# Window sums of a graph layer: overlap added in DRAM from GpSimd, not carried through TensorE

## The chip, the cores and the metric

The kernel runs on one core of a Trainium2 chip. The metric is device time in microseconds (us), the median of several runs. One further execution was recorded by the hardware profiler; all rows and durations below are from it.

## The reference

Two graph layers run over 6250 nodes of 64 features and 206250 edges sorted by destination. The first layer is an attention layer over edges, and its result is added to x. The change lies in the second layer:

```
def _L1_gnn_ref(weight, review_feat, attn, cj, ci, prob_w, review_score_w, review_w, src_idx, dst_idx):
    pa = jax.nn.sigmoid(review_feat @ prob_w.T)
    ra = jax.nn.sigmoid(review_feat @ review_score_w.T)
    rf = review_feat @ review_w.T
    m = (weight[src_idx] * pa + rf * (ra * attn[:, None])) * cj[src_idx]
    h = jax.ops.segment_sum(m, dst_idx, num_segments=ci.shape[0])
    return h * ci
...
h = jnp.maximum(_layernorm(x, axis=-1), 0.0)
x = x + _L1_gnn_ref(h, edge_attr_64, edge_weight, node_vec1, node_vec1_n2, ..., src, dst)
```

So for each edge a row of a node table is fetched, scaled by a gate, and summed over all edges with the same destination.

## The kernel before

Edges are cut into 404 blocks (`NB`) of 512 edges, four tiles (`T`) of 128 each. Four blocks make a quad; there are 101 quads (`NQ`). Edges are sorted by destination, so the destinations of one quad lie within a window of 128 consecutive node rows. The program checks that this holds (`fits`) and takes the windowed way; the other way (`Else`) isn't run on these data.

Each engine has a queue of its own and runs the loop `fours(eng, body)`: the first quad and the last are written out, the 99 between are a hardware loop, and in each quad the body is called for m = 0, 1, 2, 3. Engines meet only through semaphores (`wait_ge`, `then_inc`). In the second layer, for block b = 4 * quad + m:

- SP loads source indices, edge features and edge weights (L563 to L565) into one of four buffers, after the gathers and the terms that used that buffer are done.
- GpSimd (POOL) waits for those loads and issues four indirect DMAs (L754), one for each tile, each fetching 128 rows of `src_table` by index. `settle` is a semaphore increment in its queue.
- VectorE (DVE) multiplies the features by the two gate vectors (L1476) and reduces them (L1482), makes a one-hot matrix of each edge's place in the window (L1498, `hot`), and after the sigmoid of ScalarE (ACT, L982) forms the terms: L1504 on the fetched rows, L1507, and L1510 on the features.
- TensorE (PE) multiplies the one-hot matrix by the terms (L1788) and sums a whole quad, 16 such products, in one PSUM bank, 128 rows by 128 columns.
- ACT copies that bank to `window_sum` (L992) once in a quad, at m = 0 of the next one, and itself issues a plain DMA of the 128 rows of 512 bytes to the DRAM tensor `sums1[0]` at the quad's first node (L995). Each copy waits until the write of the quad before has landed (`window_added`).

The windows of two neighbouring quads overlap. The plain write of one quad overwrites rows that the quad before wrote, so what was summed there must be carried on. For that, DVE builds a 128 by 128 shift matrix, `carry_hot`, once in a quad (L1489, `match_carry`), and PE multiplies it by the previous `window_sum` as the first product into the bank (L1786). The shifts come from `carry_at`, which is made once near the program's start, and the same lines check that quads never go backwards.

The first layer sums its quads in another way: POOL issues four accumulating DMAs in a quad (`add_rows`, L670), each of 32 rows of 1044 bytes, among its gathers (L657).

At the end SP reads `sums1[0]` back (L581), PE projects the feature half (L1804, L1810), and the result is written out.

Of the kernel before, what the change touches and what calls it, by code (L numbers as in the profile page):

```python
# [29 lines left out]
ALU = mybir.AluOpType  # L30
# [43 lines left out]
def gnn(nc, x, src, dst, src_rows, dst_rows, dst_all, edge_attr, edge_weight, node_vec, node_vec1, node_vec1_n2,  # L74
        w1, gate_w2, msg_w2, prob_w, score_w, review_w, out):
    ctx = ExitStack()
    with ctx:
        def sb(name, shape, dt=F32):
            return ctx.enter_context(nc.sbuf_tensor(name, shape, dt))
# [122 lines left out]
        carry_hot = parts_flat[0][:, 4 * WT:4 * WT + WIN]  # L202
        carry_at = sb("carry_at", [P, NQ])
        carry_from = beta_scaled[:, 0:NQ - 1]
# [93 lines left out]
        carry_ready = sem("carry_ready")  # L298
        carry_step = sem("carry_step")
# [293 lines left out]
        def _(pool):  # L593
# [163 lines left out]

            def edges1_windows(b, quad, m):

                gather1_windows(b, quad, m)  # L760

            pool.wait_ge(tables, 48)
            with pool.If(fit):
                fours(pool, edges1_windows)
            with pool.Else():
                gather1(0, 0, 0)
                gather1(1, 0, 1)
                blocks(pool, edges1)
                for t in range(T):
                    pool.wait_ge(scattered1[t], 16 * NB)  # L770
                pool.sem_inc(sums1_landed, 1)
                for c in range(NCH):
                    pool.wait_ge(part_in1[c % 2], 64 * (c // 2 + 1))
                    nc.gpsimd.tensor_tensor(parts[c % 2][:, 2, :, 0:W1], parts[c % 2][:, 2, :, 0:W1],
                                            parts[c % 2][:, 3, :, 0:W1], ALU.add).then_inc(part_sum1, 1)

        @block.scalar
        def _(act):
# [208 lines left out]
            def copy_window(quad):  # L987

                first = window_start(act, 4 * quad)
                act.wait_ge(summed1_done, 4 * quad + 4)  # L990
                wait(act, window_added, 16 * quad)
                nc.scalar.activation(window_sum[:, :], ps_beta[0][0:WIN, 0:W1], ACT.Copy).then_inc(window_copied, 1)  # L992
                act.wait_ge(window_copied, quad + 1)
                settle(act)
                act.dma_start(sums1[0][bass.ds(first, WIN), :], window_sum[:, :]).then_inc(window_added, 16)  # L995

            with act.If(fit):
                fours(act, edges1_windows)
                copy_window(NB // 4 - 1)
                act.wait_ge(window_added, 16 * NQ)  # L1000
                act.sem_inc(sums1_landed, 1)
# [13 lines left out]
        def _(dve):  # L1015
# [210 lines left out]
            quad_firsts = ps_sum[:, 0:NB].rearrange("p (w a) -> p w a", a=4)[:, :, 0]  # L1226
            nc.vector.memset(carry_at[:, 0:1], 0.0).then_inc(carry_step, 1)
            nc.vector.tensor_copy(carry_from[:, :], quad_firsts[:, 0:NQ - 1]).then_inc(carry_step, 1)
            dve.wait_ge(carry_step, 2)
            nc.vector.tensor_tensor(carry_at[:, 1:NQ], quad_firsts[:, 1:NQ], carry_from[:, :], ALU.subtract).then_inc(carry_step, 1)  # L1230
# [3 lines left out]
            dve.wait_ge(carry_step, 3)  # L1234
            nc.vector.tensor_reduce(out=reach[:, 7:8], in_=carry_at[:, :], axis=AX.X, op=ALU.min).then_inc(carry_step, 1)
            dve.wait_ge(carry_step, 4)
            dve.wait_ge(fits_step, 5)
            nc.vector.tensor_tensor(reach[:, 2:3], reach[:, 2:3], reach[:, 7:8], ALU.min).then_inc(carry_step, 1)
            nc.vector.tensor_tensor(carry_at[:, :], spare[:, 0:1].broadcast_to([P, NQ]), carry_at[:, :], ALU.subtract).then_inc(carry_step, 1)
            dve.wait_ge(carry_step, 6)  # L1240
            nc.vector.tensor_scalar(carry_at[:, :], carry_at[:, :], float(NP), None, ALU.subtract).then_inc(carry_step, 1)
# [243 lines left out]
            def match_carry(quad):  # L1485

                if not (isinstance(quad, int) and quad == 1):
                    dve.wait_ge(summed1_done, 4 * quad - 3)
                nc.vector.tensor_scalar(carry_hot, columns[:, :], carry_at[:, bass.ds(quad, 1)], None,  # L1489
                                        ALU.is_equal).then_inc(carry_ready, 1)  # L1490

            def edges1_windows(b, quad, m):
                edge_gates(b, quad, m)
                if m == 0 and not first_four(b):
                    match_carry(quad)
# [58 lines left out]
        def _(pe):  # L1554
# [222 lines left out]
            def edges1_windows(b, quad, m):  # L1777
                pe.wait_ge(terms1_step, 4 * b + 4)
                pe.wait_ge(hot_ready, b + 1)
                if m == 0:  # L1780
                    if first_four(b):
                        pe.wait_ge(beta_ready, 2 * NB)
                    else:
                        pe.wait_ge(window_copied, quad)
                        pe.wait_ge(carry_ready, quad)
                        nc.tensor.matmul(ps_beta[0][0:WIN, 0:W1], carry_hot, window_sum[:, :], start=True, stop=False)  # L1786
                for t in range(T):
                    last = nc.tensor.matmul(ps_beta[0][0:WIN, 0:W1], hot[m % 2][:, t, :].bitcast(F32), terms1_windows[m][:, t, :],  # L1788
                                            start=(first_four(b) and b == 0 and t == 0), stop=(m == 3 and t == T - 1))
# [72 lines left out]
```

## Time and profile before

| | before |
|---|---|
| median of 3 runs | 6225.0 us (6224.17 to 6226.13) |
| the profiled execution's own time | 6225.19 us |
| its span, first to last instruction | 6223.4 us |
| busy: DVE / PE / POOL / ACT | 76% / 69% / 60% / 41% of the span |
| second layer's edge loop, about 4000 to 6160 us: busy POOL / DVE / PE / ACT | 1672.9 / 1239.1 / 868.6 / 111.1 us of 2160 |

The shares of the whole span mix a first layer, in which PE and DVE are the busiest, with a second, in which POOL is. The time of POOL in rows is that of descriptor generation for DMAs; the short gaps between two such instructions are listed as idle "issue". PEld is the weight load of PE, an engine name with a q (SPq, ACTq) is its instruction queue.

### The profile page before, as it was taken

Reading aid. Unit: us, or ns where it says so; the run is one execution under the profiler, and the core shown is the slowest. Engines: PE = TensorE matmul, PEld = TensorE weight load, DVE = VectorE, ACT = ScalarE, POOL = GpSimd, SP = SyncE. Lnnn points to the kernel's source line nnn. Section 1 sums busy time; section 2 is a strip of 40 time slices with the busy share of each in tenths; the row PEclk is TensorE's granted clock in tenths of the full one; section 3 lists DMA queues with packets and bytes.
Section 4 is the critical chain, followed back from the end, with each engine's and each line's share of the span. In section 5 each row is a group of like instructions: output and inputs, shape, how many; then the busy total and the mean of one; then the engine's idle time right before and its main releaser. Section 6 shows DMA issues by size and latency. Waiting matters only on the chain.

```text
span 6223.4 us, 118400 instructions
## 1 busy us (share of the span) xinstructions
PE 4290.6 (69%) x24269; PEld 2704.2 (43%) x24269; DVE 4733.0 (76%) x10234; ACT 2536.5 (41%) x6055; POOL 3735.9 (60%) x3698
## 2 busy tenths in 40 slices
PE   3611799999999999999999998144434344443434
PEld 1211455555555555555555554133333333333334
DVE  6988688898888988889888887755555555555554
ACT  1200577777777777777777776000000000000000
POOL 0400466666666666666666665377777777777774
PEclk9955899999999999999999999555555555555555
DMA  8400333333333333333333333222222222222222
GB/s 248 168 0 11 86 79 79 80 78 79 79 78 80 78 81 78 79 80 78 80 79 78 80 78 66 76 53 54 52 53 53 52 53 53 53 53 53 53 52 62
DMA packets 485530, 452.11 MB, mean 73 GB/s; under 512 B 281672, under 2 KB 372041, under 8 KB 483593
## 3 DMA queue, kind: packets, MB, share of 16 engines
q0 software_dynamic: 122816, 174.24, 14.7%
q1 hardware_dynamic: 321118, 246.02, 13.6%
q10 hardware_dynamic: 41552, 31.37, 1.9%
q8 instruction: 14, 0.23, 0.0%
q14 instruction: 30, 0.25, 0.0%
HBM read 363.66 MB, written 87.55 MB: 73 GB/s over the span
## 4 chain that ended last, share of the span: by engine, by line
PE 43%; POOL 19%; issue 15%; DVE 14%; DMA 5%; ACT 3%; SPq 1%; POOLq 0%; DVEq 0%; ACTq 0%
POOL ends L754 10%; POOL work L754 9%; PE ps_hidden L1586 8%; PE ps_beta L1638 8%; PE ps_hidden L1587 7%; PE ps_beta L1646 7%; DVE work L1296 6%; PE ps_alpha L1620 4%; DVE work L1154 3%; PE ps_sum L1657 3%; ACT beta_scaled L854 3%; PE ps_T L1575 3%; DMA ends<-src_table,gather_sb 1%; DMA attn<-in_edge_weight 1%; PE ps_alpha L1629 1%
## 5 line engine op out<-in xcount | busy, mean ns | idle before, releaser
L657 POOL DMA_INDIRECT ends<-split_table,src_sb x808 | 777.8, 963 | 1275.9 <-issue 1269.3
L1788 PE MATMUL ps_beta<-work,equal 128*128 128x128 f32 x3232 | 820.9, 436 | 1035.4 <-DVE work L1510 1035.4
L1788 PEld LDWEIGHTS ps_beta<-work,equal 128*128 128x128 f32 x3232 | 724.1, 329 | 1123.7 <-issue 990.3
L1154 DVE TENSOR_TENSOR work<-work,ps_hidden 128x512 f32<-128x512 f32 x1616 | 1103.7, 683 | 19.5 <-ACT work L802 6.8
L1586 PE MATMUL ps_hidden<-ends_parts,w_high 128*128 128x512 f32 x2424 | 1066.8, 440 | 51.0 <-DVE work L1154 47.5
L754 POOL DMA_INDIRECT work<-src_table,src_sb x808 | 865.9, 1072 | 336.7 <-issue 227.1
L657 POOL DMA_INDIRECT ends<-split_table,gather_sb x808 | 814.4, 1008 | 316.3 <-issue 234.2
L802 ACT ACTIVATE work<-ps_hidden 128x512 f32<-128x512 f32 x1616 | 959.4, 601 | 50.9 <-issue 13.1
L754 POOL DMA_INDIRECT ends<-src_table,gather_sb x808 | 825.4, 1022 | 246.3 <-issue 243.8
L1587 PE MATMUL ps_hidden<-ends_hot,window 128*128 128x512 f32 x2424 | 955.2, 394 | 0.0
L982 ACT ACTIVATE gates<-dots 128x8 f32<-128x8 f32 x404 | 84.2, 208 | 2015.0 <-DVE dots L1482 2015.0
L1638 PE MATMUL ps_beta<-work,msg_w_sb 128*64 128x512 f32 x3232 | 805.8, 608 | 0.4 <-DVE work L1154 0.2
L1159 DVE TENSOR_TENSOR beta<-beta_scaled,ps_beta 128x512 f32<-128x512 f32 x808 | 553.1, 685 | 304.7 <-ACT beta_scaled L854 301.5
L854 ACT ACTIVATE beta_scaled<-ps_beta 128x512 f32<-128x512 f32 x808 | 489.1, 605 | 563.3 <-PE ps_beta L1638 563.3
L1586 PEld LDWEIGHTS ps_hidden<-ends_parts,w_high 128*128 128x128 f32 x2424 | 455.9, 188 | 571.3 <-DVE work L1154 508.0
L802 ACT ACTIVATE scaled<-ps_hidden 128x512 f32<-128x512 f32 x808 | 488.6, 605 | 251.1 <-PE ps_hidden L1587 250.3
L1154 DVE TENSOR_TENSOR work<-scaled,ps_hidden 128x512 f32<-128x512 f32 x808 | 547.8, 678 | 1.8 <-ACT scaled L802 1.8
L1646 PE MATMUL ps_beta<-ident,beta 128*128 128x128 f32 x3232 | 507.6, 280 | 0.8 <-DVE beta L1159 0.7
L1587 PEld LDWEIGHTS ps_hidden<-ends_hot,window 128*128 128x128 f32 x2424 | 458.4, 189 | 55.9
L1646 PEld LDWEIGHTS ps_beta<-ident,beta 128*128 128x128 f32 x3232 | 358.0, 141 | 168.0 <-issue 166.0
L1504 DVE TENSOR_TENSOR work<-work,gates 128x256 f32<-128x256 f32 x202 | 89.8, 445 | 448.3 <-DMA work<-src_table,src_sb 448.3
L1504 DVE TENSOR_TENSOR work<-ends,gates 128x256 f32<-128x256 f32 x202 | 87.6, 434 | 449.6 <-DMA ends<-src_table,gather_sb 449.6
(166 smaller groups left out, 6534.2 us busy)
## 6 DMA issues: line engine op xcount, KB each, us to landing
window<-window_table SPq DMA_DIRECT2D x808, 96.2 KB
dst_rows_sb<-by_src SPq DMA_DIRECT2D x404, 128.0 KB
window_table<-parts SPq DMA_DIRECT2D x50, 770.0 KB, 3.3
ends<-in_edge_attr SPq DMA_DIRECT2D x202, 128.0 KB
key_rows<-in_edge_attr SPq DMA_DIRECT2D x202, 128.0 KB
sums<-key_rows POOLq DMA_DIRECT2D x404, 32.6 KB
sums<-parts ACTq DMA_DIRECT2D x10, 1305.0 KB, 14.9
ends<-split_table,src_sb POOLq DMA_INDIRECT x808
```

The costliest lines, as they stand in the source:

```text
L657: pool.indirect_dma_start(out=ends[m][:, t, :], out_offset=None, in_=split_table, in_offset=bass.IndirectOffsetOnAxis(ap=src_windows[m][:, ...
L754: pool.indirect_dma_start(out=ends1_windows[m][:, t, :], out_offset=None, in_=src_table, in_offset=bass.IndirectOffsetOnAxis(ap=src_window ...
L802: nc.scalar.activation(scaled[k % NL][:, :], ps_hidden[k % NL][:, :], ACT.Copy, scale=SLOPE).then_inc(scaled_ready, 1)
L854: nc.scalar.activation(beta_scaled[:, a * B:(a + 1) * B], ps_beta[a][:, :], ACT.Copy, scale=SLOPE).then_inc(beta_scaled_ready, 1)
L1154: nc.vector.tensor_tensor(hidden[k][:, :], scaled[k % NL][:, :], ps_hidden[k % NL][:, :], ALU.max).then_inc(hidden_ready, 1)
L1159: nc.vector.tensor_tensor(beta_T[a], beta_scaled[:, a * B:(a + 1) * B], ps_beta[a][:, :], ALU.max).then_inc(beta_ready, 1)
L1296: nc.vector.tensor_tensor(o, of[0], of[1], op).then_inc(sort_step, 1)
L1586: nc.tensor.matmul(o, w1_high[:, k * P:(k + 1) * P], ends_parts[j][:, :], start=True, stop=False)
L1587: nc.tensor.matmul(o, window[j][:, k * P:(k + 1) * P], ends_hot[j][:, :], start=False, stop=True).then_inc(hidden_done, 1)
L1638: last = nc.tensor.matmul(ps_beta[a][i * D:(i + 1) * D, :], msg_w2_sb[:, 2 * a + i, :], hidden[2 + 2 * a + i][:, :], start=True, stop=True)
L1646: last = nc.tensor.transpose(ps_beta[a][:, t * P:(t + 1) * P], beta_T[a][:, t * P:(t + 1) * P], ident[:, :])
L1788: last = nc.tensor.matmul(ps_beta[0][0:WIN, 0:W1], hot[m % 2][:, t, :].bitcast(F32), terms1_windows[m][:, t, :], start=(first_four(b) and ...
```

## The change

The overlap is no longer carried. Each quad's sum starts from zero, and the window is added to `sums1[0]` by an accumulating DMA, issued by POOL, between the gathers of m = 2 and those of m = 3 of the following quad. ACT only copies. The shift matrix, its product, the preparation of `carry_at` and the check on its sign are gone. `sums1[0]` is set to zero in the first layer in both kernels.

```diff
-        carry_hot = parts_flat[0][:, 4 * WT:4 * WT + WIN]
-        carry_at = sb("carry_at", [P, NQ])
-        carry_from = beta_scaled[:, 0:NQ - 1]
...
+            def add_window(quad):
+
+                first = window_start(pool, 4 * quad)
+                pool.wait_ge(window_copied, quad + 1)
+                settle(pool)
+                if not (isinstance(quad, int) and quad == 0):
+                    pool.wait_ge(window_added, 16 * quad)
+                    settle(pool)
+                pool.dma_start(sums1[0][bass.ds(first, WIN), :], window_sum[:, :],
+                               accum_op=ALU.add).then_inc(window_added, 16)
+
             def edges1_windows(b, quad, m):
 
                 gather1_windows(b, quad, m)
+                if m == 2 and not first_four(b):
+                    add_window(quad - 1)
 
             with pool.If(fit):
                 fours(pool, edges1_windows)
+                add_window(NB // 4 - 1)
+                pool.wait_ge(window_added, 16 * (NB // 4))
+                pool.sem_inc(sums1_landed, 1)
...
             def copy_window(quad):
 
-                first = window_start(act, 4 * quad)
                 act.wait_ge(summed1_done, 4 * quad + 4)
                 wait(act, window_added, 16 * quad)
                 nc.scalar.activation(window_sum[:, :], ps_beta[0][0:WIN, 0:W1], ACT.Copy).then_inc(window_copied, 1)
-                act.wait_ge(window_copied, quad + 1)
-                settle(act)
-                act.dma_start(sums1[0][bass.ds(first, WIN), :], window_sum[:, :]).then_inc(window_added, 16)
...
                 copy_window(NB // 4 - 1)
-                act.wait_ge(window_added, 16 * NQ)
-                act.sem_inc(sums1_landed, 1)
...
-            quad_firsts = ps_sum[:, 0:NB].rearrange("p (w a) -> p w a", a=4)[:, :, 0]
-            nc.vector.memset(carry_at[:, 0:1], 0.0).then_inc(carry_step, 1)
-            nc.vector.tensor_copy(carry_from[:, :], quad_firsts[:, 0:NQ - 1]).then_inc(carry_step, 1)
-            nc.vector.tensor_tensor(carry_at[:, 1:NQ], quad_firsts[:, 1:NQ], carry_from[:, :], ALU.subtract).then_inc(carry_step, 1)
-            nc.vector.tensor_reduce(out=reach[:, 7:8], in_=carry_at[:, :], axis=AX.X, op=ALU.min).then_inc(carry_step, 1)
-            nc.vector.tensor_tensor(reach[:, 2:3], reach[:, 2:3], reach[:, 7:8], ALU.min).then_inc(carry_step, 1)
-            nc.vector.tensor_tensor(carry_at[:, :], spare[:, 0:1].broadcast_to([P, NQ]), carry_at[:, :], ALU.subtract).then_inc(carry_step, 1)
-            nc.vector.tensor_scalar(carry_at[:, :], carry_at[:, :], float(NP), None, ALU.subtract).then_inc(carry_step, 1)
...
             def edges1_windows(b, quad, m):
                 edge_gates(b, quad, m)
-                if m == 0 and not first_four(b):
-                    match_carry(quad)
...
                         pe.wait_ge(window_copied, quad)
-                        pe.wait_ge(carry_ready, quad)
-                        nc.tensor.matmul(ps_beta[0][0:WIN, 0:W1], carry_hot, window_sum[:, :], start=True, stop=False)
                 for t in range(T):
                     last = nc.tensor.matmul(ps_beta[0][0:WIN, 0:W1], hot[m % 2][:, t, :].bitcast(F32), terms1_windows[m][:, t, :],
-                                            start=(first_four(b) and b == 0 and t == 0), stop=(m == 3 and t == T - 1))
+                                            start=(m == 0 and t == 0), stop=(m == 3 and t == T - 1))
```

## Rows read from the trace of the kernel before

**Rows 1.** Busy time by engine, 4000 to 6160 us, with PE clock, DMA share, GB/s.

```profile
4000.00:6160.00 2160.00, 868.58 (x3400) 755.09 (x3400) 1239.09 (x3698) 111.08 (x500) 1672.89 (x1599) 0.50 0.25 53
```

**Rows 2.** Groups by line, same stretch: count, busy us, mean ns, idle before.

```profile
L754 POOL DMA_INDIRECT work<-src_table,src_sb x800 | 857.8, 1072 | 243.9 <-issue 225.0 <-DMA attn<-in_edge_weight 18.9
L754 POOL DMA_INDIRECT ends<-src_table,gather_sb x806 | 823.5, 1022 | 245.6 <-issue 243.2 <-DMA attn<-in_edge_weight 2.4
...
L1489 DVE TENSOR_SCALAR parts<-columns,carry_at 128x128 f32<-128x128 f32 x100 | 27.6, 276 | 0.0
```

**Rows 3.** Timeline, m = 1's last gather, m = 2's four: start, duration, idle before.

```profile
5001.88 0.95 POOL L754 DMA_INDIRECT work<-src_table,src_sb  x1 [0.30 <-issue]
...
5003.14 0.94 POOL L754 DMA_INDIRECT ends<-src_table,gather_sb  x1 [0.30 <-issue]
5004.30 0.42 DVE L1504 TENSOR_TENSOR work<-work,gates 128x256 f32<-128x256 f32 x1 [2.21 <-DMA work<-src_table,src_sb]
5004.39 1.16 POOL L754 DMA_INDIRECT ends<-src_table,gather_sb  x1 [0.30 <-issue]
...
5005.30 0.75 DVE L1476 TENSOR_TENSOR work<-key_rows,dots_w 128x256 f32<-128x256 f32 x2
...
5005.85 1.02 POOL L754 DMA_INDIRECT ends<-src_table,gather_sb  x1 [0.30 <-issue]
...
5006.62 0.68 DVE L1498 TENSOR_TENSOR equal<-columns,offset 128x512 fp32r<-128x512 f32 x1
...
5007.18 0.95 POOL L754 DMA_INDIRECT ends<-src_table,gather_sb  x1 [0.30 <-issue]
```

**Rows 4.** Timeline at m = 0, shift matrix beside a gather; the last such gather.

```profile
4023.18 0.28 DVE L1489 TENSOR_SCALAR parts<-columns,carry_at 128x128 f32<-128x128 f32 x1
...
4023.37 0.68 DVE L1498 TENSOR_TENSOR equal<-columns,offset 128x512 fp32r<-128x512 f32 x1
4023.40 1.51 POOL L754 DMA_INDIRECT work<-src_table,src_sb  x1 [0.30 <-issue]
...
6100.81 1.51 POOL L754 DMA_INDIRECT work<-src_table,src_sb  x1 [0.30 <-issue]
```

**Rows 5.** Timeline, one-hot matrix beside a gather without the shift matrix.

```profile
5108.21 0.68 DVE L1498 TENSOR_TENSOR equal<-columns,offset 128x512 fp32r<-128x512 f32 x1
...
5108.43 1.28 POOL L754 DMA_INDIRECT work<-src_table,src_sb  x1 [0.30 <-issue]
```

**Rows 6.** Timeline of POOL in the first layer, an accumulating DMA among gathers.

```profile
3003.41 0.95 POOL L657 DMA_INDIRECT ends<-split_table,src_sb  x1 [0.30 <-issue]
3004.36 0.94 POOL L670 DMA_DIRECT2D sums<-key_rows  x1
3005.61 1.05 POOL L657 DMA_INDIRECT ends<-split_table,src_sb  x1 [0.30 <-issue]
```

**Rows 7.** Timeline, end of the first layer: copy, first and last add, read-back.

```profile
3874.27 0.39 ACT L861 ACTIVATE key_rows<-ps_sum 128x261 f32<-128x261 f32 x1 [4.20 <-PE ps_sum L1657]
3875.48 0.76 POOL L670 DMA_DIRECT2D sums<-key_rows  x1 [10.83 <-ACT key_rows L861]
...
3885.42 0.76 POOL L670 DMA_DIRECT2D sums<-key_rows  x1 [2.12 <-DMA sums<-key_rows]
3887.76 0.85 SPq L521 DMA_DIRECT2D parts<-sums  x2
```

**Rows 8.** Timeline of the second layer: a copy, and POOL at m = 2 after it.

```profile
5018.53 0.28 ACT L992 ACTIVATE window_sum<-ps_beta 128x128 f32<-128x128 f32 x1 [0.59 <-PE ps_beta L1788]
...
5024.06 0.95 POOL L754 DMA_INDIRECT ends<-src_table,gather_sb  x1 [0.30 <-issue]
```

**Rows 9.** Timeline, end of the second layer's loop: last copy, read-back.

```profile
6167.15 0.28 ACT L992 ACTIVATE window_sum<-ps_beta 128x128 f32<-128x128 f32 x1 [7.86 <-PE ps_beta L1788]
...
6169.27 0.99 SPq L581 DMA_DIRECT2D parts<-sums  x2
```

**Rows 10.** Timeline of DVE near the start, behind the preparation of the shifts.

```profile
65.95 3.43 DVE L1246 TENSOR_TENSOR table_sb<-centered,parts 128x3136 f32<-128x3136 f32 x1 [10.02 <-DMA col_table<-table_sb]
```

More of the change, by code:

```diff
@@ L297, in gnn @@
         window_added = sem("window_added")
-        carry_ready = sem("carry_ready")
-        carry_step = sem("carry_step")
         sums1_landed = sem("sums1_landed")
@@ L1225, in _ @@
                                     .broadcast_to([P, NB // 4, 4 * T]), ALU.subtract).then_inc(fits_step, 1)
-            quad_firsts = ps_sum[:, 0:NB].rearrange("p (w a) -> p w a", a=4)[:, :, 0]
-            nc.vector.memset(carry_at[:, 0:1], 0.0).then_inc(carry_step, 1)
-            nc.vector.tensor_copy(carry_from[:, :], quad_firsts[:, 0:NQ - 1]).then_inc(carry_step, 1)
-            dve.wait_ge(carry_step, 2)
-            nc.vector.tensor_tensor(carry_at[:, 1:NQ], quad_firsts[:, 1:NQ], carry_from[:, :], ALU.subtract).then_inc(carry_step, 1)
             dve.wait_ge(fits_step, 3)
@@ L1233, in _ @@
             nc.vector.tensor_reduce(out=reach[:, 2:3], in_=offset[:, :], axis=AX.X, op=ALU.min).then_inc(fits_step, 1)
-            dve.wait_ge(carry_step, 3)
-            nc.vector.tensor_reduce(out=reach[:, 7:8], in_=carry_at[:, :], axis=AX.X, op=ALU.min).then_inc(carry_step, 1)
-            dve.wait_ge(carry_step, 4)
-            dve.wait_ge(fits_step, 5)
-            nc.vector.tensor_tensor(reach[:, 2:3], reach[:, 2:3], reach[:, 7:8], ALU.min).then_inc(carry_step, 1)
-            nc.vector.tensor_tensor(carry_at[:, :], spare[:, 0:1].broadcast_to([P, NQ]), carry_at[:, :], ALU.subtract).then_inc(carry_step, 1)
-            dve.wait_ge(carry_step, 6)
-            nc.vector.tensor_scalar(carry_at[:, :], carry_at[:, :], float(NP), None, ALU.subtract).then_inc(carry_step, 1)
             nc.vector.tensor_copy(h_parts[0].bitcast(F32R), centered[:, :, :]).then_inc(parts_split, 1)
@@ L1483, in edge_gates @@
                                             op=ALU.add).then_inc(dot_step, 1)
[L1485 to L1490, printed above, removed]
             def edges1_windows(b, quad, m):
                 edge_gates(b, quad, m)
-                if m == 0 and not first_four(b):
-                    match_carry(quad)
                 if not early(b):
```

## The prediction

> **What bounds the kernel now.** I read the page's first two parts, to split the span into its layers, and then asked which engine never rests where the change lies. From about 4000 to 6160 us the busy times by engine [rows 1] show POOL with 1672.9 us of 2160 in 1599 gathers. That looks like slack of 487 us, but it isn't. The groups by line [rows 2] put POOL's idle time at 489.5 us before 1606 gathers, 0.30 us before each, nearly all "issue", and in the timeline [rows 3] every gather has that 0.30 in front of it, whatever the other engines do. The gap is part of the price of a gather: POOL issues back to back. A quad of 16 gathers takes 2160 / 1599 x 16 = 21.6 us. DVE waits 2.21 us in every block for the fetched rows [rows 3], PE is busy 40% and ACT 5% [rows 1]. So POOL sets the pace of the second layer, and what leaves PE, ACT or DVE there counts only if it touches POOL; what comes to POOL counts in full.
>
> It does get touched. A gather in the clear takes 0.95 us. In rows 3 the four gathers of a block take 0.94, 1.16, 1.02 and 0.95. The one at 5004.39 begins while DVE's L1504 runs (5004.30 to 4.72) and ends 0.83 after it. The one at 5005.85 begins inside the pair L1476 (5005.30 to 6.05) and ends 0.82 after it. The one at 5007.18 meets the last 0.12 us of L1498 (to 5007.30), ends 0.83 after it and loses nothing. The gather at 5108.43 [rows 5] meets L1498 ending at 5108.89 and ends 0.82 after it, at 1.28 us. I take this as a rule of this trace: a gather that begins inside one of these DVE instructions of two inputs is held until that instruction ends, and then needs 0.83 us. The rows' mean of 1.047 us over 1606 gathers [rows 2] against 0.95 says that holds cost 0.1 x 16 = 1.6 us of a quad's 21.6.
>
> **Off the path: PE, ACT, setup.** The carry's product leaves PE, the DMA issue and its register load leave ACT. Both engines have cover: in that stretch PE rests 60% of the time and ACT 95% [rows 1]. I cost them at nothing; without that cover they would be worth 0.8 us of PE a quad at most. The preparation of `carry_at` (seven small DVE instructions) ends ahead of a wait of DVE of 10.02 us for a table's DMA [rows 10], and is absorbed by it: nothing.
>
> **The shift matrix leaves DVE.** L1489 runs 0.28 us, 100 times [rows 2]. DVE's own time is covered by its wait of 2.21 us. But L1489 pushes L1498 back: at 4023.18 it starts, L1498 starts 0.19 later, at 4023.37, just ahead of a gather at 4023.40, which is held to 1.51 us [rows 4]. This is the first of 84 such gathers of 1.47 to 1.52 us, the last is at 6100.81. Without L1489 L1498 would start about where L1489 did, 0.22 ahead of the gather, and that is the situation of rows 5: 1.28. Gain 0.20 to 0.23 us, 84 times: -17 us.
>
> The Trainium skill (GPSIMD Engine Reference, Key points) has GpSimd share its SBUF interfaces with VectorE, in contention with instructions in a 2-port mode or with two SBUF inputs. The rows agree for L1504, L1476 and L1498, which have two inputs. By the same rule L1489, of one input, could hold a gather itself, and its removal would be worth up to the whole 0.56 of 4023.40, not 0.2: that is the faster rival's mechanism below.
>
> **POOL gets 100 adds in the loop and one behind it.** The nearest row for the accumulating DMA is the first layer's L670, 32 rows of 1044 bytes. Among gathers [rows 6] the next gather starts 2.20 us after the one before, where 0.95 + 0.30 = 1.25 is usual: the add costs 0.95. Alone it takes 0.76 [rows 7]; this is the lower bound. The new one has 128 rows of 512 bytes: four times the rows, twice the bytes. A gather also handles 128 rows, and takes 0.95. If the difference of 0.19 between 0.76 and 0.95 is what 96 rows more cost, the new add costs 0.95 + 0.19 = 1.14. Upper bound: all of the 0.76 grows with rows, 3.04 + 0.19 = 3.2. I take 1.15, since the gather with the same rows is the nearest.
>
> The Trainium skill (DMA: Bandwidth & Descriptors, Anatomy of one DMA) says "You can emit a lot of descriptors before the incremental cost shows up". By it the add would cost what the small one does, 0.95; the next paragraph shows the sum to be the same.
>
> **What the add does to the block behind it.** DVE's times follow from the landing of m = 2's last gather, so they stay while POOL's four gathers of m = 3 slide. Take the end of the last gather before them as zero; rows 3 show this for m = 2 behind m = 1, and I take m = 3 behind m = 2 to have the same form. From 5002.83: L1504 1.47 to 1.89, L1476 2.47 to 3.22, L1498 3.79 to 4.47; the fourth gather ends at 5.30. With an add of 1.15, the gathers start at 1.46 (beside L1504: 0.95 to 1.26, to 2.41 or 2.72), at 2.71 or 3.02 (beside L1476: to 3.72 or 4.05), at 4.02 or 4.35 (L1498: held until 4.47 + 0.83 = 5.30), at 5.60, which ends at 6.55. With an add of 0.95 or 1.25 the third gather is again tied to L1498's end, and the fourth ends at 6.53 to 6.55. So +1.25 us a quad for every price between 0.95 and 1.25. With 0.76 it is between +0.6 and +1.25. With 1.7 (all of it doubled with the bytes) it is +1.4, up to +2.5 if L1510 holds the first gather. With 3.2 all DVE work is passed: +2.9.
>
> 100 x 1.25 = +125 us.
>
> **The waits that move to POOL.** Behind the waiting add in POOL's queue stand m = 3's gathers, and DVE waits for those. `window_copied`: ACT's copy ends at 5018.81, POOL starts the quad's m = 2 gathers at 5024.06 and the add four gathers later [rows 8]: over 5 us of slack even at the start of m = 2. `window_added`: the add before was issued one quad, 21.6 us, earlier, and the first layer's add is read back 2.34 us after its start [rows 7]. ACT's next copy comes more than 8 us after the add (it stands four gathers of m = 3 and about as many of the next m = 0 ahead of the copy), against 2.34. The first layer's queue does the same register load and waits with its adds in line without a gap [rows 6]. Nothing for all of them. If the copy's slack were gone, each us that POOL waits would be 100 us.
>
> **The tail.** Before, SP reads back 1.84 us after the end of the last copy (6167.43 to 6169.27) [rows 9]. In the first layer the copy's end (3874.66) is 0.82 ahead of the add's start, and the add's start 2.34 ahead of the read [rows 7]; with 0.19 for more rows, 3.35. +1.5 us.
>
> **Sum.** -17 + 125 + 1.5 = +109.5 us on the profiled execution's own 6225.2, which is within 0.2 of the median of the runs shown: 6334.7 us, 1.76% slower.
>
> **The rivals.**
> - *A dearer add.* Descriptor generation grows with rows or bytes. For: only the 32-row add is in the trace, and the rows are four times as many. Against: a gather of 128 rows takes 0.95. From +1.4 to +2.9 a quad: 6350 to 6500 us.
> - *A cheaper add.* At 0.76 and with L1498 missed, +0.6 a quad: 60 - 17 + 1.5, 6270 us.
> - *No change.* The add falls into POOL's idle time. For: POOL is idle 23% of the stretch [rows 1]. Against: it is 0.30 before each gather, and rows 6 show an add lengthening the row of gathers by 0.95. 6225 us.
> - *Faster.* Gathers fall out of step with DVE. Place: holds of 1.6 us a quad, 0.56 of them behind L1489. If L1489 is itself a holder, and the add moves the gathers of all blocks clear of DVE's instructions, all 1.6 go against 0.76 to 0.95: -65 to -84 us, 6145 to 6160. It decides where the holds lost exceed the add's price. Against: DVE's work starts when gathers land (its 2.21 us wait), so it falls into step again in each block; only one block of four has an add.
> - *A wait on POOL.* The copy is late for the add. Against: 5 us of slack. 1 us short gives 6435.
>
> **How the numbers follow.** The main case, an add of 0.95 to 1.6 with the waits covered, gets 0.62; its own range is 6300 to 6365. Dearer add 0.17, cheaper add 0.08, no change 0.05, faster 0.04, a wait 0.04. The range that leaves two in ten out is 6275 to 6415: all of the main case, most of the cheaper, and the lower part of the dearer. 0.2% is 12 us, about what a measurement of this kernel can tell from no change. Faster 0.04, same 0.05, slower 0.91.
>
> **What the profile after would show.** 101 adds of 0.9 to 1.0 us each among the same 1616 gathers, POOL without longer gaps, a quad of 22.7 us, the loop's last gather about 108 us later. The gathers of m = 3 hold longer than now, and the ones near 1.5 us at m = 0 are gone, replaced by 1.28. The first layer stays within 1 us. The prediction fails if an add takes more than 1.6 us, if POOL shows idle time ahead of adds, or if the holds vanish instead of moving.

## The result and the profile after

| | before | changed |
|---|---|---|
| median | 6225.27 us (8 runs) | 6326.18 us (6324.99 to 6327.92, 8 runs) |
| ratio | | 1.0163, 95% interval 1.0152 to 1.0174 |
| profiled execution's own time / span | 6225.19 / 6223.4 us | 6325.63 / 6323.9 us |

The change costs 1.63%, 100.9 us. The forecast was 6334.7 us in a range of 6275 to 6415. Two views lead the reading: the busy times of all engines as in [rows 1], then the groups by line of POOL from 3990 to 6270 us, which answer to [rows 2]:

```profile
4000.00:6160.00 2160.00, 788.58 (x3056) 680.24 (x3056) 1162.43 (x3441) 106.28 (x478) 1694.56 (x1625) 0.50 0.25 50
```

```profile
L749 POOL DMA_INDIRECT ends<-src_table,gather_sb x807 | 846.8, 1049 | 245.3 <-issue 242.5 <-DMA attn<-in_edge_weight 2.7
L749 POOL DMA_INDIRECT work<-src_table,src_sb x800 | 832.3, 1040 | 243.8 <-issue 241.0 <-ACT window_sum L1002 2.7
...
L761 POOL DMA_DIRECT2D sums<-window_sum x101 | 103.1, 1021 | 7.9 <-ACT window_sum L1002 7.8
```

In the same 2160 us POOL issues 1625 DMAs instead of 1599, 1 in 17 of them an add, so fewer gathers; PE and DVE do less because the loop as a whole is slower; the granted clock of PE is 0.50 in both rows, so it isn't the cause. The idle time in front of gathers is the 0.30 us each that it was. The adds take 1.02 us each and wait 7.9 us in total, 7.75 of it before the last, at the end of the program. So nothing waits for a copy in the loop: the price is POOL's own time.

Where the 100.5 us of span came in shows in the first and the last gather, the last add and the read-back. Timeline rows of the changed kernel:

```profile
3978.60 1.08 POOL L749 DMA_INDIRECT work<-src_table,src_sb  x1 [90.76 <-DMA src_table<-table_sb]
...
6259.13 0.94 POOL L749 DMA_INDIRECT ends<-src_table,gather_sb  x1 [0.30 <-issue]
...
6266.69 0.28 ACT L1002 ACTIVATE window_sum<-ps_beta 128x128 f32<-128x128 f32 x1 [9.04 <-PE ps_beta L1769]
6267.83 0.98 POOL L761 DMA_DIRECT2D sums<-window_sum  x1 [7.75 <-ACT window_sum L1002]
6270.50 1.00 SPq L576 DMA_DIRECT2D parts<-sums  x2
```

and the two of before that answer to the first and the second:

```profile
3976.89 1.08 POOL L754 DMA_INDIRECT work<-src_table,src_sb  x1 [90.71 <-DMA src_table<-table_sb]
...
6159.51 0.95 POOL L754 DMA_INDIRECT ends<-src_table,gather_sb  x1 [0.30 <-issue]
```

The first layer ends 1.7 us later, the edge loop takes 2280.5 instead of 2182.6 us (+97.9), and from the last gather to the read-back it is 11.4 instead of 9.8 (+1.6). The rest is 0.7 shorter. A quad, from the loop's 1616 gather starts, takes 22.59 instead of 21.62 us.

One quad's add and the gathers of m = 3 behind it, with the DVE instructions of two inputs, to be laid beside [rows 3]:

```profile
5010.45 0.95 POOL L749 DMA_INDIRECT ends<-src_table,gather_sb  x1 [0.30 <-issue]
...
5011.39 1.02 POOL L761 DMA_DIRECT2D sums<-window_sum  x1
5012.72 1.06 POOL L749 DMA_INDIRECT ends<-src_table,gather_sb  x1 [0.30 <-issue]
5012.85 0.42 DVE L1487 TENSOR_TENSOR work<-ends,gates 128x256 f32<-128x256 f32 x1 [2.20 <-DMA ends<-src_table,gather_sb]
...
5013.85 0.75 DVE L1468 TENSOR_TENSOR work<-key_rows,dots_w 128x256 f32<-128x256 f32 x2
...
5014.07 1.04 POOL L749 DMA_INDIRECT ends<-src_table,gather_sb  x1 [0.30 <-issue]
...
5015.18 0.68 DVE L1481 TENSOR_TENSOR equal<-columns,offset 128x512 fp32r<-128x512 f32 x1
...
5015.42 1.26 POOL L749 DMA_INDIRECT ends<-src_table,gather_sb  x1 [0.30 <-issue]
...
5016.98 0.94 POOL L749 DMA_INDIRECT ends<-src_table,gather_sb  x1 [0.30 <-issue]
```

Counted from 5011.40 the gathers start at 1.32, 2.67, 4.02 and 5.58, and the last ends at 6.52. The third is held to 1.26 us and ends 0.82 after the one-hot matrix (L1481, until 5015.86). In [rows 3] the last ended at 5.30: +1.22 us for an add of 1.02. The gather right behind the add takes 1.06 us although it begins 0.13 before DVE's L1487. All 100 gathers behind an add take 1.06 to 1.07, whether L1487 begins 0.09 or 0.2 us later, and the one behind the first layer's add in [rows 6] takes 1.05. So an add costs 1.02 and 0.11 more on the gather behind it, 1.13 in all.

### The profile page after: what moved, and what is told of

The parts are those of the page before. It is cut to its first block, busy times and chain, and to the rows that moved or that the text cites. A ratio compares the mean times of both kernels' runs of the same rounds, so it can differ in the third digit from the quotient of the medians.

```text
span 6323.9 us, 117890 instructions
## 1 busy us (share of the span) xinstructions
PE 4246.7 (67%) x24069; PEld 2660.6 (42%) x24069; DVE 4716.9 (75%) x10127; ACT 2536.0 (40%) x6054; POOL 3788.2 (60%) x3799
## 2 busy tenths in 40 slices
DMA packets 485530, 452.11 MB, mean 71 GB/s; under 512 B 281672, under 2 KB 372041, under 8 KB 483593
## 4 chain that ended last, share of the span: by engine, by line
PE 42%; POOL 21%; issue 16%; DVE 13%; DMA 3%; ACT 3%; POOLq 1%; SPq 0%; DVEq 0%; ACTq 0%
POOL ends L749 11%; POOL work L749 9%; PE ps_hidden L1569 8%; PE ps_beta L1621 8%; PE ps_hidden L1570 7%; PE ps_beta L1629 7%; DVE work L1288 6%; PE ps_alpha L1603 4%; DVE work L1159 3%; PE ps_sum L1640 3%; ACT beta_scaled L865 3%; PE ps_T L1558 3%; PE ps_alpha L1612 1%; POOL sums L761 1%; DVE parts L1250 1%
## 5 line engine op out<-in xcount | busy, mean ns | idle before, releaser
L1769 PE MATMUL ps_beta<-work,equal 128*128 128x128 f32 x3232 | 834.1, 440 | 1556.9 <-DVE work L1493 1556.9
L749 POOL DMA_INDIRECT work<-src_table,src_sb x808 | 840.3, 1040 | 336.7 <-issue 243.2
L749 POOL DMA_INDIRECT ends<-src_table,gather_sb x808 | 847.8, 1049 | 245.6 <-issue 242.8
L1487 DVE TENSOR_TENSOR work<-ends,gates 128x256 f32<-128x256 f32 x202 | 86.6, 429 | 574.4 <-DMA ends<-src_table,gather_sb 574.4
L1487 DVE TENSOR_TENSOR work<-work,gates 128x256 f32<-128x256 f32 x202 | 87.6, 434 | 443.3 <-DMA work<-src_table,src_sb 443.3
```

Source lines behind the costliest of these rows:

```text
L749: pool.indirect_dma_start(out=ends1_windows[m][:, t, :], out_offset=None, in_=src_table, in_offset=bass.IndirectOffsetOnAxis(ap=src_window ...
```

## The experiments

Ratios are to the kernel before, run on the same chip with them. For each profiled run the table gives what I averaged over the loop's 1616 gathers: the time of a quad and how much its 16 gathers take beyond 0.945 us each (the holds).

| run | kernel before on its chip, us | ratio, 95% interval | quad, us | holds in a quad, us |
|---|---|---|---|---|
| before / the same again | 6225 / 6226 | 1 / 1.0003 (0.9993 to 1.0013) | 21.62 / 21.63 | 1.63 / 1.64 |
| changed / the same again | 6225 / 6226 | 1.0163 (1.0152 to 1.0174) / 1.0168 (1.0151 to 1.0185) | 22.59 / 22.58 | 1.59 / 1.58 |
| no add | 6212 | 0.9983 (0.9974 to 0.9991) | 21.41 | 1.42 |
| shift matrix back | 6212 | 1.0188 (1.0175 to 1.0201) | 22.69 | 1.69 |
| shift matrix late | 6212 | 0.9983 (0.9974 to 0.9991) | 21.34 | 1.34 |
| plain write on POOL | 6212 | 1.0036 (1.0023 to 1.0049) | 21.65 | 1.07 |
| 32 rows | 6213 | 1.0156 (1.0140 to 1.0171) | 22.46 | 1.55 |
| two adds | 6213 | 1.0250 (1.0234 to 1.0266) | 23.04 | 1.21 |
| add at m = 0 | 6213 | 1.0263 (1.0247 to 1.0278) | 23.07 | 1.21 |
| one-hot early, on before | 6213 | 0.9849 (0.9835 to 0.9862) | 20.55 | 0.56 |
| one-hot late, on before | 6226 | 1.0071 (1.0051 to 1.0092) | 22.12 | 2.12 |
| one-hot early, on changed | 6226 | 1.0049 (1.0032 to 1.0066) | 21.86 | 0.86 |

Quads and holds compare only between runs on chips of one sort. On the chips where the kernel before takes 6212 and 6213 us, DVE's first product on fetched rows starts 1.51 to 1.54 us after a block's last gather, averaged over each of m = 1 to 3 in each of eight profiles; on the others it is 1.46 to 1.48. That shifts the collisions. Here is the block before the add in the run with 32 rows, where it is still the changed kernel's:

```profile
5000.67 0.95 POOL L749 DMA_INDIRECT work<-src_table,src_sb  x1 [0.31 <-issue]
...
5001.93 0.94 POOL L749 DMA_INDIRECT ends<-src_table,gather_sb  x1 [0.30 <-issue]
5003.14 0.49 DVE L1487 TENSOR_TENSOR work<-work,gates 128x256 f32<-128x256 f32 x1 [2.26 <-DMA work<-src_table,src_sb]
5003.17 0.94 POOL L749 DMA_INDIRECT ends<-src_table,gather_sb  x1 [0.30 <-issue]
...
5004.42 1.02 POOL L749 DMA_INDIRECT ends<-src_table,gather_sb  x1 [0.30 <-issue]
...
5005.53 0.68 DVE L1481 TENSOR_TENSOR equal<-columns,offset 128x512 fp32r<-128x512 f32 x1
...
5005.74 1.28 POOL L749 DMA_INDIRECT ends<-src_table,gather_sb  x1 [0.30 <-issue]
```

The second gather begins 0.03 us after L1487 and isn't held, so the fourth comes earlier and is held to 1.28. On average the fourth gather of m = 1 and 2 takes 1.17 us in this run and 1.01 in the changed kernel.

**The add left out.**

```diff
             def add_window(quad):
-                first = window_start(pool, 4 * quad)
                 pool.wait_ge(window_copied, quad + 1)
                 settle(pool)
-                if not (isinstance(quad, int) and quad == 0):
-                    pool.wait_ge(window_added, 16 * quad)
-                    settle(pool)
-                pool.dma_start(sums1[0][bass.ds(first, WIN), :], window_sum[:, :],
-                               accum_op=ALU.add).then_inc(window_added, 16)
```

> The changed kernel with the accumulating DMA left out (so the second layer's window sums never reach DRAM; the copies and the order of the queues stay). Theory, the add and the holds it shifts are the whole cost and the shift matrix is a small gain: the loop falls back to 21.63 us a quad less 0.17 to 0.25 for the shift matrix that is gone, so about 20 us below the kernel before, 6205 (6200 to 6210). Rival, something else in the change costs (first layer, waits, the copy): well above 6225. Rival, the shift matrix held gathers by itself (0.56 us a quad or more): 6170 or below.

Measured 6203.8 against 6212.3 us, ratio 0.9983: 8 to 11 us below, where 20 were expected. That 6203.8 lies in the expected 6200 to 6210 is due to the chip. The add and what follows from it are 1.0163 - 0.9983 = 1.8% or 112 us. The rest of the change is a small gain, about half the expected size, and no cost hides elsewhere.

**The shift matrix put back into the changed kernel.**

```diff
             def edges1_windows(b, quad, m):
                 edge_gates(b, quad, m)
+                if m == 0 and not first_four(b):
+                    match_carry(quad)
```

> The changed kernel with the shift matrix made again by VectorE in its old place, of constant shifts, and used by nothing. Theory, it delays the one-hot matrix by 0.19 us into a gather's start: 0.18 to 0.26 us a quad more, 18 to 26 us above the changed kernel's 6326, so 6344 to 6352, and gathers of about 1.5 us at m = 0 are back. Rival, an instruction of one input and 0.28 us inside VectorE's rest of 2.2 us costs nothing: 6326. Rival, it holds gathers by itself: 6380 or more.

Ratio 1.0188 against 1.0163 and 1.0168 for the changed kernel: 0.20 to 0.25% more, 12 to 16 us, less than the 18 to 26 expected. The interval lies just above the changed kernel's first and overlaps that of its repeat. 43 gathers of 1.4 us and over are back where the changed kernel had none. One of them, in the timeline:

```profile
5027.00 0.28 DVE L1487 TENSOR_SCALAR parts<-columns,carry_at 128x128 f32<-128x128 f32 x1
5027.19 0.69 DVE L1496 TENSOR_TENSOR equal<-columns,offset 128x512 fp32r<-128x512 f32 x1
5027.21 1.51 POOL L753 DMA_INDIRECT work<-src_table,src_sb  x1 [0.30 <-issue]
```

**The shift matrix made later, in the kernel before.**

```diff
                 edge_gates(b, quad, m)
-                if m == 0 and not first_four(b):
-                    match_carry(quad)
...
                 nc.vector.tensor_tensor(feat_gate[:, :], gates[:, 1, :], attn_windows[m][:, :], ALU.mult).then_inc(terms1_step, 1)
+                if m == 0 and not first_four(b):
+                    match_carry(quad)
                 dve.wait_ge(gathered1w[m], 64 * (quad + 1))
```

> The kernel before with the shift matrix made after the weights' product at m = 0, in VectorE's wait for the gathered rows, instead of ahead of the one-hot matrix. Theory: the one-hot matrix starts 0.19 us earlier and no gather starts beside the shift matrix there, so the same gain as without it, 18 to 26 us: 6199 to 6207. Rival, its cost is its place in PE's carry or VectorE's time: no gain, 6225.

Ratio 0.9983, the same as without shift matrix and add. So L1489 costs by its place: the same instruction, in DVE's wait for rows, is free, with the carry and its product still there. The size is again 11 us instead of 18 to 26; that 6200.5 lies in the expected 6199 to 6207 is due to the chip. All gathers of 1.4 us and over are gone. The smaller gain fits the chip: with the shift matrix in its old place the two profiles on chips of this sort have 43 and 36 such gathers (shift matrix back, plain write on POOL), where the first trace of the kernel before has 84. The kernel before itself was not profiled there.

**A plain write from POOL, with the carry kept.**

```diff
             def copy_window(quad):
-                first = window_start(act, 4 * quad)
...
-                act.dma_start(sums1[0][bass.ds(first, WIN), :], window_sum[:, :]).then_inc(window_added, 16)
...
+                pool.dma_start(sums1[0][bass.ds(first, WIN), :], window_sum[:, :]).then_inc(window_added, 16)
```

> The kernel before, with its carry, but the plain write issued by GpSimd in the place where the changed kernel adds. Theory, the cost is GpSimd's time for 128 rows' descriptors, whether they accumulate or not: 1.0 us each and 1.25 a quad with the holds behind it, so +122 and a tail of 1.5 above the kernel before, 6345 to 6352. Rival, the accumulation is what is dear: near 6225 to 6290.

Ratio 1.0036, 24 us instead of 125: the theory as I wrote it fell. The timeline shows two things:

```profile
5010.40 0.95 POOL L754 DMA_INDIRECT ends<-src_table,gather_sb  x1 [0.31 <-issue]
5011.35 0.58 POOL L766 DMA_DIRECT2D sums<-window_sum  x1
5012.23 0.97 POOL L754 DMA_INDIRECT ends<-src_table,gather_sb  x1 [0.30 <-DMA attn<-in_edge_weight]
5013.50 0.94 POOL L754 DMA_INDIRECT ends<-src_table,gather_sb  x1 [0.30 <-issue]
5014.75 0.94 POOL L754 DMA_INDIRECT ends<-src_table,gather_sb  x1 [0.30 <-issue]
5016.00 0.94 POOL L754 DMA_INDIRECT ends<-src_table,gather_sb  x1 [0.30 <-issue]
```

Without accumulation the same 128 rows take 0.58 us, not 1.02. And with that size hardly one of the four gathers behind it is held: the block of m = 3 takes 5.04 us on average, that of m = 1 in the same trace 5.38. That gives back 0.34 of the 0.58 and leaves 0.24 a quad, the 24 us measured.

In this trace a gather also begins inside a pair of DVE's reductions, which have one input:

```profile
4277.16 0.74 DVE L1491 TENSOR_REDUCE dots<-work 128x4 f32<-128x256 f32 x2
4277.31 0.94 POOL L754 DMA_INDIRECT ends<-src_table,gather_sb  x1 [0.30 <-issue]
```

It ends 0.35 us after the pair. No hold: all 16 gathers that begin inside a reduction in the kernel before take 0.94 to 0.95 us too.

**An add of 32 rows, and two adds of 64.**

```diff
-                pool.dma_start(sums1[0][bass.ds(first, WIN), :], window_sum[:, :],
+                pool.dma_start(sums1[0][bass.ds(first, WIN0), :], window_sum[0:WIN0, :],
```

> The changed kernel with an add of the first 32 of the window's 128 rows (so the other 96 rows of each window are left out of the sums). The plain write of 128 rows took GpSimd 0.58 us and the accumulating one 1.02, so the price is read as one for accumulating rows: 0.6 to 0.75 us for 32. By the rule of holds the sum isn't proportional: the second gather behind it then starts about 2.2 us after the block's zero, beside the features' product of the terms (2.13 to 2.55), and is held; +0.6 to +1.25 us a quad against the kernel before's block, so 20 to 65 us below the changed kernel, ratio to the kernel before 1.006 to 1.014. Rival, only the price of the add counts (0.3 to 0.4 us less): 30 to 40 us less. Rival, price independent of rows: ratio 1.0163 as the changed kernel.

```diff
+                for a in range(2):
+                    pool.dma_start(sums1[0][bass.ds(first + a * (WIN // 2), WIN // 2), :],
+                                   window_sum[a * (WIN // 2):(a + 1) * (WIN // 2), :],
+                                   accum_op=ALU.add).then_inc(window_added, 16)
```

> The changed kernel with the window added by two DMAs of 64 rows, one behind the other. If an accumulating DMA is a fixed part of about 0.5 and 0.5 for 128 rows, the two take 1.5 to 1.7 us instead of 1.02. By the rule of holds the last gather of the block then ends at 6.7 or 7.8 instead of 6.5: 20 to 130 us above the changed kernel, ratio 1.019 to 1.037. Rival, the price is all in the rows: two of 64 cost as one of 128, ratio 1.016. Rival, the full fixed price twice, and as much again for holds: above 1.04.

The first row is of the run with 32 rows, the second of the one with two adds:

```profile
5007.02 0.94 POOL L761 DMA_DIRECT2D sums<-window_sum  x1
```

```profile
5008.21 1.85 POOL L762 DMA_DIRECT2D sums<-window_sum  x2
```

A quarter of the rows takes 0.94 (median 0.93) instead of 1.02, and the ratio, 1.0156, can't be told from the changed kernel's: the rival of a price independent of rows was right, and my 0.6 to 0.75 wrong. Two adds of 64 rows take 1.85 us. An accumulating DMA is a fixed price of about 0.9 us here. Against the run with 32 rows, on the same chip, the second add costs 0.92 us of POOL (1.85 less 0.93), but the quad is only 0.58 longer, with holds 0.34 lower. The ratio of 1.025 lies in the range expected from the rule of holds, though the range came from a smaller price and a larger slide: the number is right by luck.

**The add two blocks earlier.**

```diff
-                if m == 2 and not first_four(b):
+                if m == 0 and not first_four(b):
                     add_window(quad - 1)
```

> The changed kernel with the add between the gathers of m = 0 and m = 1, two blocks earlier. There the copy ends only 0.4 us before GpSimd is free, and 0.86 us passed from the copy's end to the add at the program's end: the add should wait 0.4 to 0.5 us with GpSimd idle. By the rule of holds that wait is taken from the holds behind it (the third gather is tied to the one-hot matrix's end either way), so the time stays within 15 us of the changed kernel's, ratio 1.014 to 1.019. Rival, a wait on GpSimd counts in full: 40 to 90 us more, ratio 1.023 to 1.031.

```profile
5020.19 0.94 POOL L749 DMA_INDIRECT work<-src_table,src_sb  x1 [0.30 <-issue]
...
5021.14 0.28 ACT L1002 ACTIVATE window_sum<-ps_beta 128x128 f32<-128x128 f32 x1 [0.48 <-PE ps_beta L1769]
5022.34 0.98 POOL L761 DMA_DIRECT2D sums<-window_sum  x1 [1.21 <-ACT window_sum L1002]
```

POOL is ready at 5021.13, just as the copy starts, and idles 1.21 us. I had expected 0.4 to 0.5. In other quads it idles 0.52; over the 100 adds in the loop the mean is 0.89. The ratio of 1.0263 is about 60 us above the changed kernel, in the rival's range, 0.6 us a quad: the holds again give back about 0.3. It shows what the place at m = 2 is worth: the slack of 5 us read from [rows 8] is real, and two blocks earlier there is none.

**The one-hot matrix earlier, in the kernel before.** Besides the late shift matrix:

```diff
             def edge_gates(b, quad, m):
...
+                if not early(b):
+                    dve.wait_ge(summed1_done, b - 1)
+                nc.vector.tensor_tensor(hot[m % 2][:, :, :], ..., ALU.is_equal).then_inc(hot_ready, 1)
                 wait(dve, gates_ready, b)
                 for a in range(2):
                     dve.wait_ge(dot_step, 4 * b + 1 + a)
                     nc.vector.tensor_reduce(out=dots[:, a, :], in_=products[:, a, :, :], axis=AX.X,
```

> The kernel before, with the shift matrix made late (as in the run of that name) and the one-hot matrix made between the products and their reduction, 0.74 us earlier, in every block. A reduction has one input and holds no gather in the trace. Theory: the gathers of 1.28 us beside the one-hot matrix go too, another 0.33 us a quad or so, 35 to 60 us below the kernel before, ratio 0.990 to 0.9945, and below the run with the late shift matrix (0.9983). Rival, DVE's order means nothing beyond the shift matrix: 0.998. Rival, the gates come later and DVE becomes late for GpSimd: above 1.

Ratio 0.9849: 6120.2 against 6213.3 us, faster than both kernels, and by more than expected. Its busy times by engine in the loop, and its gathers by group (3990 to 6060 us):

```profile
4000.00:6050.00 2050.00, 866.32 (x3392) 753.11 (x3392) 1286.82 (x3691) 110.86 (x499) 1563.65 (x1596) 0.50 0.28 55
```

```profile
L754 POOL DMA_INDIRECT ends<-src_table,gather_sb x808 | 797.5, 987 | 246.2 <-issue 245.9 <-DMA attn<-in_edge_weight 0.3
L754 POOL DMA_INDIRECT work<-src_table,src_sb x800 | 778.0, 973 | 243.8 <-issue 243.8
```

No work left the kernel. 1596 DMAs need 2050 us instead of the 2160 for 1599 in [rows 1], the gaps are the same, and the mean gather is 0.98 instead of 1.047 us. 9 gathers take 1.20 us or more, where there were 196. The cleanest comparison is with the late shift matrix, from which only the place of the one-hot matrix differs, on a chip of the same sort: holds and quad both fall by 0.79 us, and the ratio by 0.0134, 83 us. That is more than the 35 to 60 us expected, which fits the fourth gathers being held longer on these chips than in the trace of [rows 3]. What the order gains for this kernel on a chip of 6226 us was not run.

**The one-hot matrix later, in the kernel before.**

```diff
                 nc.vector.tensor_tensor(feat_gate[:, :], gates[:, 1, :], attn_windows[m][:, :], ALU.mult).then_inc(terms1_step, 1)
+                nc.vector.tensor_tensor(hot[m % 2][:, :, :], ..., ALU.is_equal).then_inc(hot_ready, 1)
```

> The kernel before with the one-hot matrix made behind the weights' product, about 0.15 us later, in every block. By the rule of holds it then runs until about 4.6 us behind the block's zero, and the last gather of a block, which starts at 4.35, is held to 5.43 instead of 5.30: 0.13 us a block, 404 blocks, +30 to +55 us, ratio 1.005 to 1.009. Rival, DVE's order means nothing: 1.000. Rival, the shift matrix no longer pushes it into a gather at m = 0: a gain of 10 us that hides the loss.

```profile
5006.30 0.69 DVE L1500 TENSOR_TENSOR equal<-columns,offset 128x512 fp32r<-128x512 f32 x1
5006.39 1.42 POOL L754 DMA_INDIRECT work<-src_table,src_sb  x1 [0.30 <-issue]
```

The last gather of a block is held until 0.82 us after the one-hot matrix ends, as the rule says. Ratio 1.0071, +44 us, inside the expected 1.005 to 1.009, but by luck: two misses cancel. The one-hot matrix begins 4.23 us behind the block's zero, not 3.94, as it now stands behind a product that waits for ACT's gates:

```profile
5006.20 0.16 DVE L1497 TENSOR_TENSOR feat_gate<-gates,attn 128x4 f32<-128x4 f32 x1 [0.28 <-ACT gates L982]
```

So the gather takes 1.42 us and not the 1.08 forecast, and the blocks of m = 1 to 3 grow by 0.26 to 0.39 us each, not 0.13. The block of m = 0 shrinks by 0.46 us, from 5.64 to 5.18, with its gathers near 1.5 us gone: the third rival, at 46 us and not 10. Between this run and the one before lie 2.2%, by the places of two instructions on an engine that is never the bound.

**The one-hot matrix earlier, in the changed kernel.**

> The changed kernel with the one-hot matrix made between the products and their reduction. That order took the holds of the kernel before from 1.6 to 0.5 us a quad. Theory, with few holds the add costs its own 1.02 us and no more: a quad of 20.55 + 1.0 = 21.55 us, 95 to 105 us below the changed kernel, ratio to the kernel before 0.999 to 1.003. Rival, the add's slide of the gathers makes new holds: 1.005 or more. Rival, the holds absorb part of the add: 0.997 or less.

The edit is that of the early one-hot matrix, without the shift matrix. Ratio 1.0049, 74 us below the changed kernel: neither 1.000 nor the full difference. Against the kernel before with the same order the ratio is 0.0200 higher, 124 us or 1.2 a quad: 1.02 for the add, 0.11 for the gather behind it, and about 0.1 for new holds. The two ran on chips of different sorts, so the last part isn't shown.

**Both kernels once more.**

> The kernel before once more, for a profile beside the others of its chip, where its median was 6212 to 6213 us instead of 6225. Theory: what differs is how many gathers are held, since its first layer has no reason to change: a ratio of 1.000 to itself, and a quad of 21.50 instead of 21.62 us with fewer gathers of 1.5. Rival, the 12 us are in the first layer.

> The changed kernel on the same chip as the others: the ratio to the kernel before should be 1.015 to 1.0175 again, so 6306 to 6322 us. It gives the one-chip base for the runs with the shift matrix back, 32 rows, two adds and the add at m = 0.

The ratios repeat, 1.0003 and 1.0168. This chip ran the kernel before in 6226 us, like the first, so the quad of 21.50 us and the changed kernel's 6306 to 6322 us did not come (21.63 and 6329), and there is no profile of the kernel before from a chip of 6212. The later start of DVE's products on those chips, shown above, is the one difference that the traces show between the chips; that it makes up the 12 us is argued, not shown.

## Why the prediction was right, and where it was off

*POOL bounds the loop, its gap is part of a gather.* Every profile has the 0.30 us in front of each gather, and the total moved with POOL's adds, waits and holds. But "what comes to POOL counts in full" doesn't hold: a plain write of 0.58 us cost 0.24 a quad, a second add of 0.92 cost 0.58, a wait of 0.89 about 0.6. The add of 1.02 cost more than itself.

*The rule of holds.* A gather beginning inside a DVE instruction of two inputs ends 0.81 to 0.87 us after it, mostly 0.82. For the block behind the add it gave starts of 1.46, 2.71, 4.02, 5.60 and an end at 6.55; measured were 1.32, 2.67, 4.02, 5.58 and 6.52. The end is right to 0.03 us; the first start is off by what the add's price was. Turned round, the rule made the faster version. Two cases lie outside it: a gather that begins in the same 0.03 us as L1504 mostly isn't held, and the gather behind a DMA of POOL's own is longer, 1.06 us. The Trainium skill (GPSIMD Engine Reference, Key points) states the contention with instructions of two SBUF inputs; the traces agree, 0.95 against up to 1.51 us, and the reductions of one input hold nothing. Whether the shift matrix, of one input, holds a gather by itself stays open: with the one-hot matrix early, in the kernel before, 51 gathers begin within 0.01 us of it and take 0.94 to 0.95,

```profile
5011.88 0.29 DVE L1494 TENSOR_SCALAR parts<-columns,carry_at 128x128 f32<-128x128 f32 x1
5011.88 0.95 POOL L754 DMA_INDIRECT work<-src_table,src_sb  x1 [0.30 <-issue]
```

but so begun, L1504 doesn't hold them either. The gathers of [rows 4], which begin 0.03 us into L1498 with the shift matrix still running, are held in full.

*The add's price.* 1.15 in the sum (and 0.9 to 1.0 in the list of what the profile would show); 1.02 measured, and 1.13 with the lengthening of the gather behind it, which the prediction left out. The sum didn't depend on it, as said: 0.93 (32 rows) and 1.02 give ratios that can't be told apart. But the reason given for 1.15 was partly wrong, and its nearness to 1.13 is luck. Accumulating is what is dear: the plain write takes 0.58. The Trainium skill (DMA: Bandwidth & Descriptors, Anatomy of one DMA) says "You can emit a lot of descriptors before the incremental cost shows up"; the runs agree, 96 rows more cost 0.09 us. The dearer add, 17 in 100, was ruled out by the row of 1021 ns.

*The block behind the add.* +1.25 forecast; the blocks of m = 2 and m = 3 together grew from 10.61 to 11.84 us over the trace, +1.23.

*The shift matrix.* -17 forecast. The block of m = 0 shrank from 5.64 to 5.45, the expected 0.18, and the one behind it by 0.07, a follow-up that the prediction left out. By the first trace the term is about -25, if all of this is the shift matrix's. On the chips of 6212 it is -8 to -16.

*Waits, tail, setup.* No add waits in the loop: 7.9 us over 101, 7.75 in the last. The tail is +1.6 for +1.5. PE, ACT and the preparation cost nothing visible; the first layer's +1.7 us, more than the 1 us named, is within what the loop's start moved among the runs (3976.4 to 3982.0).

The 9 us between the sum of 109.5 and the span's 100.5 are the shift matrix (8) and the block (2), with terms of 1 to 2 us of both signs beside them.

*The rivals.* No change, a wait and the cheaper add are refuted by rows. The faster one, gathers out of step with DVE, exists as a mechanism: it gave back more than half of the plain write's 0.58 us. In no run did it give back more than an added operation cost.

## What to carry to other kernels

Where GpSimd issues DMAs without rest, read each gather's duration beside VectorE's instructions: their order on an engine that is never late can be worth more than any instruction removed, here 1.3% for moving the one-hot matrix alone (0.9983 to 0.9849). Work moved onto the engine that sets the pace costs its own time plus or minus the collisions it shifts. One block of the timeline gives the direction of those, and gave the size for the add; for the other moves the size had to be measured, as a start 0.06 us later on another chip changes which gathers are held. Prefer a plain write from another queue to an accumulating one from GpSimd where the sum can be carried on an engine with rest.

## What the runs showed of the hardware that I had not expected

- An accumulating DMA from GpSimd has a nearly fixed price: 0.93 us for 32 rows of 512 bytes, 1.85 for two of 64, 1.02 for 128; the plain one of 128 rows took 0.58. The gather behind it takes 1.06 us instead of 0.945, behind the plain one 0.97.
- It also makes more packets than GpSimd's plain write. GpSimd's queue moved these in the kernel before, the changed one and the one with the plain write:

```profile
q0 software_dynamic: 122816, 174.24, 14.7%
```

```profile
q0 software_dynamic: 137360, 180.87, 15.2%
```

```profile
q0 software_dynamic: 126048, 180.87, 16.4%
```

  That is 144 packets for each of 101 adds and 32 for a plain write of the same bytes. But ACT's plain write in the kernel before made 144 too, as its queue shows, first before and then changed, so the whole number of packets stays 485530:

```profile
q10 hardware_dynamic: 41552, 31.37, 1.9%
```

```profile
q10 hardware_dynamic: 27008, 24.74, 1.5%
```

- The hold goes both ways: where a DVE instruction starts in the same 0.03 us as a gather, the gather takes 0.95 and the DVE instruction (L1504) 0.45 to 0.50 instead of 0.42.
- Chips ran the same kernel 0.2% apart (6212 and 6213 against 6225 and 6226 us), as much as the smallest effects here, and which gathers are held differs between them.
